# Top-k threshold search in two 16-bit halves, with one of three counts on ScalarE

## The diff under test

The search counts whole numbers: first the upper 16 bits times 65536, then an offset (that less the level of the upper half, plus the lower 16 bits). In a round VectorE counts two candidates. ScalarE does the third as a sum of signs with `accum_out`. One product sums all three counts, into a bank where a product with constants has already been put. Two small steps pick: the votes that pass are counted, and the candidates move on by that number. All 15 rounds are unrolled on VectorE, ScalarE and TensorE. ScalarE's rounds stand ahead of its weight split for the first expert.

```diff
-    nc.vector.tensor_copy(seg_hi[:], seg[:].bitcast(BF16)...[:, :, 1])
+    nc.vector.tensor_scalar(high, halves_of[:, :, 1], 65536.0, None, ALU.mult)
...
-    def search_round(n, values, marks):
-        dve.wait_ge(cand_done, n + 1)
-        for k in range(CANDS):
-            nc.vector.tensor_scalar(marks[:, k, :], values[:], cand[:, k:k + 1].bitcast(F32), (0.5 - CAP) * E / P,
-                                    ALU.is_ge, ALU.add, accum_out=count[:, k:k + 1])
-        nc.vector.tensor_tensor(after[:]..., cand[:, CANDS - 1:CANDS].broadcast_to(...), search_i[...], ALU.bitwise_xor)
-        for k in range(CANDS):
-            ...
-            dve.wait_ge(total_full, n * CANDS + k + 1)
-            nc.vector.scalar_tensor_tensor(chosen, after[:, k + 1, :].bitcast(F32), vote_bank[k][:, 0:1], best,
-                                           ALU.min, ALU.max)
+    def search_round(n, values):
+        dve.wait_ge(cand_done, n + 1 + (n >= HI_ROUNDS))
+        for k in range(CANDS - 1):
+            nc.vector.tensor_scalar(marks[:, k, :], values, cand[:, k + 1:k + 2], 0.0,
+                                    ALU.is_ge, ALU.add, accum_out=count[:, k:k + 1])
+        nc.vector.tensor_tensor(base[:], cand[:], by_round[:, n, 0, :], ALU.add)
+        if n == 0:
+            nc.vector.tensor_copy(low, halves_of[:, :, 0])
+        dve.wait_ge(total_full, n + 1)
+        nc.vector.tensor_scalar(pass_mark[:], vote_bank[:, 0:CANDS], 0.0, 0.0, ALU.is_ge, ALU.add,
+                                accum_out=passed[:])
+        dve.wait_ge(picked, n + 1)
+        nc.vector.scalar_tensor_tensor(cand[:], by_round[:, n, 1, :], passed[:, 0:1], base[:], ALU.mult, ALU.add)
...
+    for n in range(HI_ROUNDS):
+        search_round(n, high)
+    nc.vector.scalar_tensor_tensor(offset, high, cand[:, 0:1], low, ALU.subtract, ALU.add)
+    nc.vector.tensor_copy(cand[:], second_cand)
+    for n in range(HI_ROUNDS, ROUNDS):
+        search_round(n, offset)
...
     # ScalarE, ahead of step_bf and split_f1(0, p)
+    for n in range(ROUNDS):
+        values = high if n < HI_ROUNDS else offset
+        ...
+        nc.scalar.activation(vote_mark, values, ACT.Sign, bias=cand[:, 3:4], accum_out=count[:, 2:3])
     nc.scalar.copy(step_bf[:], tile_step)
     for p in range(PIECES):
         split_f1(0, p)
...
     # TensorE
-    for k in range(CANDS):
-        pe.wait_ge(count_done, n * CANDS + k + 1)
-        nc.tensor.matmul(vote_bank[k][:, 0:1], same_expert, count[:, k:k + 1], start=True, stop=True)
+    need(pe, picked, n)
+    nc.tensor.matmul(vote_bank[:, 0:CANDS], same_expert, votes_fix, start=True, stop=False)
+    pe.wait_ge(count_done, (CANDS - 1) * (n + 1))
+    pe.wait_ge(vote_done, n + 1)
+    nc.tensor.matmul(vote_bank[:, 0:CANDS], same_expert, count[:], start=False, stop=True)
```

More of the change, by code:

```diff
@@ L15 @@
 from concourse import mybir
-F32, F32R, BF16, I32 = mybir.dt.float32, mybir.dt.float32r, mybir.dt.bfloat16, mybir.dt.int32
+F32, F32R, BF16, I32, U16 = (mybir.dt.float32, mybir.dt.float32r, mybir.dt.bfloat16, mybir.dt.int32,
+                            mybir.dt.uint16)
 ALU, ACT, AX = mybir.AluOpType, mybir.ActivationFunctionType, mybir.AxisListType
@@ L932, in stage_bc @@
         part_id = tile_up[:, 0:1]
[L933 to L937, removed]
+        table = CAP + BANK + CH + 2 + EP
+        first_cand, votes_fix = ids_sb[:, table:table + 4], ids_sb[:, table + 8:table + 11]
+        second_cand = ids_sb[:, table + 4:table + 8]
+        by_round = ids_sb[:, table + 11:].rearrange("p (n s k) -> p n s k", s=2, k=4)
+        cand = a("cand", [P, 4])
+        base = a("base", [P, 4])
+        passed = a("passed", [P, 1])
+        pass_mark = a("pass_mark", [P, CANDS])
         count = a("count", [P, CANDS])
         before = a("before", [P, 3])
-        cand = a("cand", [P, CANDS], I32)
-        after = a("after", [P, CANDS + 1, CANDS], I32)
-        pick = a("pick", [P, CANDS])
         chosenT = a("chosenT", [P, EP, P])
@@ L970, in stage_bc @@
         res = a("res", [P, SLOTS, D])
-        seg, over, level, chosen = (y[:, k, :] for k in range(4))
+        high, low, offset, seg = (y[:, k, :] for k in range(4))
+        over, level, chosen = high, low, seg
         level_n, rank = gT[:, 0, :], gT[:, 1, :]
-        marks_hi = gT[:].rearrange("p r c -> p (r c)").bitcast(BF16).rearrange("p (k c) -> p k c", c=BANK)
+        marks, vote_mark = res[:, 0:4, :].rearrange("p (k s) d -> p k (s d)", s=2), gT[:, 1, :]
         tr_bank, fc1_bank, fc2_bank = bank[0:2], bank[2:4], bank[4:6]
@@ L979, in stage_bc @@
         row_bank, base_bank = (sel_bank, idx_bank), fc2_bank[1]
-        vote_bank = fc1_bank + fc2_bank[0:1]
-        search = ((0, 1, HI_ROUNDS, seg_hi, marks_hi), (None, HI_ROUNDS, ROUNDS, seg, y[:, 1:1 + CANDS, :]))
-        LOOPS = 2
+        vote_bank = fc1_bank[0]
         b2_in, f1_in, f2_in = (sem(n) for n in ("b2_in", "f1_in", "f2_in"))
         b1_in = sems("b1_in", 2)
-        seg_full, seg_done, search_in, cand_done, count_done, total_full, after_done, picked = (
-            sem(n) for n in ("seg_full", "seg_done", "search_in", "cand_done", "count_done",
-                             "total_full", "after_done", "picked"))
+        seg_full, seg_done, high_done, low_done, offset_done, cand_done, count_done, vote_done, total_full = (
+            sem(n) for n in ("seg_full", "seg_done", "high_done", "low_done", "offset_done", "cand_done",
+                             "count_done", "vote_done", "total_full"))
+        base_done, picked = sem("base_done"), sem("picked")
         marks_done, before_full, before_done, scan_done, fits_done, chosen_done, lane_full, lane_done = (
@@ L1101, in _ @@
         def _(dve):
-            nc.vector.tensor_copy(search_i[:], search_f).then_inc(search_in, 1)
-            dve.wait_ge(search_in, 1)
-            nc.vector.tensor_copy(cand[:], search_i[:, 0:CANDS]).then_inc(cand_done, 1)
+            halves_of = seg.bitcast(U16).rearrange("p (c h) -> p c h", h=2)
+            nc.vector.tensor_copy(cand[:], first_cand).then_inc(cand_done, 1)
             dve.wait_ge(seg_full, 1)
-            nc.vector.tensor_copy(seg[:], tr_bank[0][:]).then_inc(seg_done, 1)
+            nc.vector.tensor_copy(seg, tr_bank[0][:]).then_inc(seg_done, 1)
@@ L1107, in _ @@
             dve.wait_ge(seg_done, 1)
-            nc.vector.tensor_copy(seg_hi[:], seg[:].bitcast(BF16).rearrange("p (c h) -> p c h", h=2)[:, :, 1]).then_inc(seg_done, 1)
-            dve.wait_ge(seg_done, 2)
-            def search_round(n, values, marks):
-                dve.wait_ge(cand_done, n + 1)
-                for k in range(CANDS):
-                    nc.vector.tensor_scalar(marks[:, k, :], values[:], cand[:, k:k + 1].bitcast(F32), (0.5 - CAP) * E / P,
-                                            ALU.is_ge, ALU.add, accum_out=count[:, k:k + 1]).then_inc(count_done, 1)
[L1121 to L1125, removed]
-                for k in range(CANDS):
-                    best = after[:, 0, :].bitcast(F32) if k == 0 else pick[:]
-                    chosen, signal = (pick[:], picked) if k < CANDS - 1 else (cand[:].bitcast(F32), cand_done)
-                    dve.wait_ge(total_full, n * CANDS + k + 1)
-                    if k:
-                        dve.wait_ge(picked, n * (CANDS - 1) + k)
-                    nc.vector.scalar_tensor_tensor(chosen, after[:, k + 1, :].bitcast(F32), vote_bank[k][:, 0:1], best,
-                                                   ALU.min, ALU.max).then_inc(signal, 1)
@@ L1135, in _ @@
[L1135 to L1145, removed]
+            nc.vector.tensor_scalar(high, halves_of[:, :, 1], 65536.0, None, ALU.mult).then_inc(high_done, 1)
@@ new lines, in _ @@
+            dve.wait_ge(high_done, 1)
+            def search_round(n, values):
+                dve.wait_ge(cand_done, n + 1 + (n >= HI_ROUNDS))
+                for k in range(CANDS - 1):
+                    nc.vector.tensor_scalar(marks[:, k, :], values, cand[:, k + 1:k + 2], 0.0,
+                                            ALU.is_ge, ALU.add, accum_out=count[:, k:k + 1]).then_inc(count_done, 1)
+                nc.vector.tensor_tensor(base[:], cand[:], by_round[:, n, 0, :], ALU.add).then_inc(base_done, 1)
+                if n == 0:
+                    nc.vector.tensor_copy(low, halves_of[:, :, 0]).then_inc(low_done, 1)
+                dve.wait_ge(total_full, n + 1)
+                nc.vector.tensor_scalar(pass_mark[:], vote_bank[:, 0:CANDS], 0.0, 0.0, ALU.is_ge, ALU.add,
+                                        accum_out=passed[:]).then_inc(picked, 1)
+                dve.wait_ge(picked, n + 1)
+                dve.wait_ge(base_done, n + 1)
+                nc.vector.scalar_tensor_tensor(cand[:], by_round[:, n, 1, :], passed[:, 0:1], base[:], ALU.mult,
+                                               ALU.add).then_inc(cand_done, 1)
@@ new lines, in _ @@
+            for n in range(HI_ROUNDS):
+                search_round(n, high)
```

(43 more changed lines are left out.)

## What the kernel has to compute

```python
shift = silu(t) @ W_ada.T + b_ada
h = _ln(x, ln1_g, ln1_b) + shift
...                                   # q, k, v; attention per head
x = x + o @ Wout.T
tok = x.reshape(-1, d)
gate = softmax(tok @ Wgate.T, axis=-1)
vals, idx = top_k(gate.T, bs // E)    # 1024 tokens for each expert
g = _ln(tok[idx], mlp_g, mlp_b)
y = gelu(einsum('ked,ehd->keh', g, fc1s) + b1s)
y = (einsum('keh,edh->ked', y, fc2s) + b2s) * vals.T[..., None]
tok = tok.at[idx].add(y)
```

## The kernel as it stood

| what | us |
|---|---|
| time, median of 3 runs (lowest to highest) | 1653.66 (1652.2 to 1655.4) |
| profiled execution, own time | 1651.17 |
| its span in the trace | 1649.4 |
| TensorE busy in the span | 1542.3 (94%) |
| VectorE busy | 1278.8 (78%) |
| ScalarE busy | 1085.3 (66%) |
| GpSimd busy | 941.9 (57%) |
| search, first count to end of last pick (1179.47 to 1229.65) | 50.2 |
| mean granted TensorE clock, share of full | 0.965 |

### Its profile

One profiled execution on the slowest core, in us unless ns is written; L12 is line 12 of the kernel. 1 busy time (PEld: TensorE's weight loads), 2 busy tenths in 40 slices (PEclk: granted clock), 3 DMA queues, 4 the chain that ended last, 5 costly groups with the idle time before them and its releaser, 6 DMA issues. The chain is left out here.

```text
span 1649.4 us, 47696 instructions
## 1 busy us (share of the span) xinstructions
PE 1542.3 (94%) x16246; PEld 1312.6 (80%) x16247; DVE 1278.8 (78%) x2920; ACT 1085.3 (66%) x2284; POOL 941.9 (57%) x1585
## 2 busy tenths in 40 slices
PE   4999999999999999999999999996556999999997
PEld 3788888888888888888888888885444888888876
DVE  7988988989989888888888888885584556555543
ACT  3777777777777777777777777675104556766553
POOL 5856556555565565565655655544204677766863
PEclk9999999999999999999999999998657999999999
DMA  4001001011010010110100101000302343334422
GB/s 165 21 12 41 28 28 41 27 38 31 28 40 28 28 41 27 35 33 28 40 28 28 40 28 34 28 21 31 102 24 68 62 103 95 96 71 99 100 30 27
DMA packets 56727, 77.35 MB, mean 47 GB/s; under 512 B 8160, under 2 KB 50272, under 8 KB 54496
## 3 DMA queue, kind: packets, MB, share of 16 engines
q1 hardware_dynamic: 44256, 57.58, 10.8%
q0 software_dynamic: 12288, 17.05, 6.2%
HBM read 49.17 MB, written 25.43 MB: 45 GB/s over the span
## 5 line engine op out<-in xcount | busy, mean ns | idle before, releaser
L339 POOL TENSOR_TENSOR prob<-prob,p_inv 128x512 f32<-128x512 f32 x128 | 135.2, 1057 | 393.2 <-DVE p_inv L497 393.2
L771 PE MATMUL bank<-w_hi,h_hi 128*128 128x512 f32 x768 | 330.0, 430 | 5.4 <-POOL w_lo L299 2.8
L771 PE MATMUL bank<-w_lo,h_hi 128*128 128x512 f32 x768 | 305.5, 398 | 0.0
L771 PE MATMUL bank<-w_hi,h_lo 128*128 128x512 f32 x768 | 304.8, 397 | 0.0
L351 POOL TENSOR_TENSOR raw<-raw,rstd 128x512 f32<-128x512 f32 x256 | 262.3, 1056 | 5.0
L668 ACT COPY pT<-bank 64x256 f32<-64x256 f32 x512 | 187.6, 366 | 48.1 <-PE bank L827 41.9
L649 ACT ACTIVATE sq<-raw 128x512 f32<-128x512 f32 x256 | 160.9, 628 | 41.9 <-DVE ss L468 25.3
L460 DVE COPY raw<-bank 128x512 f32<-128x512 f32 x256 | 174.9, 685 | 9.7 <-PE bank L771 6.5
L771 PEld LDWEIGHTS bank<-w_hi,h_hi 128*128 128x128 f32 x768 | 145.7, 190 | 37.2 <-POOL w_lo L299 3.3
L771 PEld LDWEIGHTS bank<-w_hi,h_lo 128*128 128x128 f32 x768 | 145.3, 189 | 34.8
L468 DVE TENSOR_REDUCE ss<-sq 128x8 f32<-128x512 f32 x256 | 166.3, 671 | 0.3 <-ACT sq L649 0.3
(11 more groups left out here) (166 smaller groups left out, 3972.0 us busy)
## 6 DMA issues: line engine op xcount, KB each, us to landing
tokx<-row SPq DMA_DIRECT2D x64, 132.0 KB, 1.8
xs<-in_x SPq DMA_DIRECT2D x64, 128.0 KB, 2.1
xr<-in_x SPq DMA_DIRECT2D x64, 128.0 KB, 2.2
out_x<-tok SPq DMA_DIRECT2D x64, 128.0 KB, 2.0
f_raw<-in_fc1T SPq DMA_DIRECT2D x8, 1024.0 KB, 5.0
f_raw<-in_fc2T SPq DMA_DIRECT2D x8, 1024.0 KB, 4.8
raw<-in_wqkvT SPq DMA_DIRECT2D x4, 512.0 KB, 5.8
v_sb<-in_wqkvT SPq DMA_DIRECT2D x2, 512.0 KB, 7.5
```

The source lines that it names most:

```text
L339: nc.gpsimd.tensor_tensor(part, part, p_inv[:, half, :].unsqueeze(2).broadcast_to((P, HB, SEQ)), ALU.mult).then_inc(prob_done, 1)
L771: last = nc.tensor.matmul(qkv_bank[b % 3][:], hh[:, r, k, :], ww[:, k, cut], start=n == 0, stop=n == 3 * KD - 1)
```

## On the chip

Change in run time: -0.4%.

| what | before | after |
|---|---|---|
| time, median (lowest to highest), us | 1653.55 (1651.46 to 1655.4) | 1648.05 (1644.37 to 1649.04) |
| ratio, 95% interval | | 0.996 (0.9951 to 0.997) |
| span of the trace | 1649.4 | 1645.4 |
| first stage ends (first transpose of the gates) | 1177.15 | 1181.91 |
| from there to the first count | 2.32 | 2.31 |

The kernel is 5.5 us faster by the medians. The table cuts each span at five points of the trace, so that each column adds up to its span. From the first stage's end to the first list the chain fell from 68.59 to 60.20 us, by 8.4 us: 10.3 us out of the search, and 1.9 us given back behind it. But the first stage, whose instructions the change leaves alone, ended 4.8 us later in this execution.

What follows compares the result with a forecast made beforehand. The prediction took the serial, unhidden search to bound the gain: 6.0 - 1.0 - 0.8 + 0.4 + 0.4 makes 5.0 us less, stated as 4.8, giving 1648.9 us, between 1645.8 and 1652.3.

Steps and rivals of the forecast that it cites:

- The search is a chain that nothing hides, and what it loses the kernel loses: Search rounds run serially through VectorE counts, TensorE vote and VectorE picks before the experts; a round's loss is the kernel's.
- A count less, and 0.27 us more behind the vote, hence 0.40 us a round: Each 3.11 us search round drops a 0.67 us count, adds a second dependent step of 0.27 us; 6.0 us over 15.
- ScalarE's count is not seen: In each round, ScalarE's 0.63 us pass and 0.19 us accumulator read end before VectorE's two counts of 1.4 us.
- Sign needs a table load, 0.8 us of which show: In the first round, Sign may need a ScalarE table load of 1.28 us, of which some 0.8 us would show.
- The pass between the halves, 1.0 us: Between the search's halves, the offset costs a pass of about 0.75 us, 1.0 us with a small copy of the candidates.
- The split moves rather than goes, 2.9 us against 2.5 us: GpSimd's weight split held up search steps some 2.9 us; moved behind the search, about 2.5 us expected in small steps there.
- The loops' seams, which unrolling removes, 0.4 us: At the seams of the search's loops, the change was to give back about 0.4 us.

## Looking back

### Why the forecast held, and which terms of its sum were off

The main cause is ScalarE's count. A round of the search is a serial chain, and the third of its three counts on VectorE now runs on ScalarE, at the same time as VectorE's first. A count steps 0.67 us, 15 rounds make 10.0 us of it. With that one count put back on VectorE, and everything else of the change kept, the path from the first stage's end to the first list of tokens grew by 10.5 us, and the kernel took 1657.3 us, 0.18% (0.06 to 0.29%) above the kernel before. So the rest of the change (the single vote, the two picks, the unrolling and the pass between the halves) gains nothing by itself: it makes that path 2.1 us longer.

The prediction said 1648.9 us; measured were 1648.05. Point by point:

- **The search is a chain that nothing hides, and what it loses the kernel loses.** It held. The path to the first list fell by 8.4 us, and the kernel by 5.5 us in the first runs and by 7.7 us by the medians when both were run once more (ratio 0.995, 0.9933 to 0.9967). The gap in the first pair of traces is the first stage, which ended 4.8 us later after the change with the same instructions; that end moved by up to 3.6 us between executions of one kernel.
- **A count less, and 0.27 us more behind the vote, hence 0.40 us a round.** This is the term that was mis-sized: a round fell by 0.55 us, from 3.11 to 2.56. The prediction took the old tail to be the vote with one pick exposed behind it. In the old trace VectorE's own chain of four dependent small steps ran beside the last vote and ended as late:

```profile
1225.45 0.17 DVE L1121 TENSOR_TENSOR after<-cand,search_i 128x12 int32<-128x12 int32 x1
1225.59 0.50 PEld L1350 LDWEIGHTS bank<-count,const_sb 128*128 128x128 f32 x2 [0.17 <-DVE y L1119]
1225.75 0.23 DVE L1132 SCALAR_TENSOR_TENSOR pick<-after,bank 128x3 f32<-128x3 f32 x1
1226.01 0.23 DVE L1132 SCALAR_TENSOR_TENSOR pick<-after,bank,pick 128x3 f32<-128x3 f32 x1
...
1226.56 0.75 DVE L1119 TENSOR_SCALAR_CACHE_REDUCE y<-y,cand 128x512 f32<-128x512 f32 x1
```

  The last pick at 1226.30 starts 0.06 us after the end of the second one: it stood behind that pick as much as behind the third vote, which took 0.59 us from 1225.59. From the end of the count steps to the next round this tail took 1.11 us; the new one, vote, mark and one pick, takes 1.23 us. The price was 0.12 us a round and not 0.27, which is 2.3 us over 15 rounds. Of the 0.15 us, 0.07 are the mark (the step that counts the votes that pass), from whose start to the pick's are 0.20 us; 0.08 are the wait behind the vote, 0.12 us for the old last pick and 0.04 us for the mark (by the ends of matmuls, which the profile models).
- **ScalarE's count is not seen.** It held: it is read out about half a microsecond before VectorE's second count (0.54 us in the second round, 0.52 us in the eighth).
- **Sign needs a table load, 0.8 us of which show.** It did not: the first Sign starts at 1184.22 us, together with VectorE's first count, and no load stands before it. (The prediction's own rows would have made 0.7 us of the 0.8: the load and ScalarE's pass and read against two counts.)

```profile
1184.22 0.72 ACT L1331 ACTIVATE gT<-y,cand 128x512 f32<-128x512 f32 x1 [6.74 <-DVE y L1107]
...
1256.62 1.28 ACT L1303 ACT_TABLE_LOAD   x1 [3.54 <-PE bank L1421]
```

  The Trainium skill, ScalarE: Activation LUTs, section "Table sets: the hidden batching unit", says that cheap functions are in every set and names relu, copy, identity and abs. In the trace Sign needs no load behind the exp of the gates, as these would not; whether every set holds it is not shown. The trace has two loads, as before the change: one at the program's start and the one of 1.28 us in front of the gelu.
- **The pass between the halves, 1.0 us.** It held: 0.99 us from 1202.21 to 1203.20.
- **The split moves rather than goes, 2.9 us against 2.5 us.** It held in size: 2.85 us in the fourth round before (6.27 us, and 3.42 us where the split was kept out of it), 2.3 us behind the search after. It was off in place: it met the last pick, the comparison with the level and the scan, and not the small steps further on, which come when GpSimd has finished. With the split put beside the counts of four rounds, these instructions were short again (0.22, 0.49 and 1.23 us) and the path lost another 2.4 us, so the hold-up is shown and not only argued. In the kernel before, the late split alone made the path 1.06 us longer.
- **The loops' seams, which unrolling removes, 0.4 us.** About 0.6 us: three rounds of the old loops were 0.31, 0.14 and 0.18 us longer than the others, even without the split.

Together the terms of the path were 5.0 us in the forecast (put on record as 4.8, without a reason) and 8.4 us in the trace. That the time came out within 1 us of the forecast is in part chance: the path gained 3.4 us more than forecast, and in the pair of profiled executions a first stage that ended 4.8 us later hid it. Run once more, the two kernels' first stages ended 0.3 us apart, and the gain by the medians, 7.7 us, was 2.9 us above the forecast.

### What to carry to other kernels

In a chain of short dependent steps, a pass is worth moving to an idle engine if it ends there before its siblings do; compare the two ends in one round, then multiply by the rounds. Before pricing a new tail, follow the old one step by step: whether its last step waits for the other engine or for its own predecessor decides what a saved step is worth. And when work of another engine is pushed out of a stage, look at what runs where it lands: here four GpSimd passes of 1.26 us cost the chain 2.3 us behind the search, and nothing beside the counts.

### What the runs showed of the hardware

GpSimd's passes of two SBUF inputs (1.26 us each when alone) held up some of VectorE's instructions and not others. Held up were small steps with two SBUF inputs (0.17 to 0.23 us alone, up to 1.33 us beside the split), a comparison of 128x512 float32 from SBUF to SBUF (0.49 us alone, 1.45 beside it) and a scan with two inputs from SBUF (1.23 against 2.16 us). It went the other way too: the pass that GpSimd began at 1226.68 us, during that scan, took 2.18 us. Not held up were the counts with an accumulator (0.74 us with or without a pass beside them) and the mark that reads PSUM (0.16 us beside the split). The Trainium skill, SBUF — State Buffer, section "SBUF: two separate sides", has VectorE and GpSimd share a pair of ports as an exclusive lock, taken by a VectorE operation with two SBUF inputs or in a 2-port mode: "whichever [...] starts first gets the pair for the whole instruction; the other fully blocks". The traces agree: every instruction of VectorE that was held here has two SBUF inputs or is the float32 pass from SBUF to SBUF, and the kinds that were not have one SBUF input and an accumulator, or read PSUM.

The counts took 0.74 us on bf16 (the first seven rounds before) and on float32 (the others) alike, so the old bf16 copy of the upper half bought no faster count.
